# Attention and FP4 FFN layer on eight cores: other instruction orders in both parts, eight weight jobs during the folding, and the first FFN row prepared within the attention part

### What does this kernel compute?

```python
# x: 32 x 2048 x 1024; per layer:
def attn(x, Wq, Wk, Wv):                    # x is a layernormed row
    q, k, v = x @ Wq.T, x @ Wk.T, x @ Wv.T
    fk = rfft(k); fk = fk / (abs(fk) + EPS)
    fq = rfft(q); fq = fq / (abs(fq) + EPS)
    fkv = cumsum(fk * rfft(v), axis=-2)     # along the sequence
    return x + irfft(fkv * conj(fq), n=D)
def fp4(x):                                 # blocks of 16 along the last dim
    scale = maximum(max(abs(xb)) / 6, 1e-12)
    return nearest_of(0, .5, 1, 1.5, 2, 3, 4, 6)(abs(xb / scale)) * sign(xb) * scale
def ffn(x, w_gate, w_up, w_down):           # 1024 -> 2816 -> 1024
    h = silu(fp4(x) @ fp4(w_gate).T) * (fp4(x) @ fp4(w_up).T)
    return fp4(h) @ fp4(w_down).T
x = x + attn(layernorm(x)); x = x + ffn(layernorm(x))
```

### Which lines change?

The memory of the quantiser's buffers moves, so that eight jobs can run during the folding; the up weights' jobs now come first and the other jobs one to a tile. TensorE's order in a tile of the attention part becomes k, q, v, cum, inverse, carry. The first FFN row is loaded, normalised, quantised and transposed within the last attention tiles, and its first chunk is multiplied ahead of the last inverse. The up weights lie in DRAM and SBUF chunk by chunk, and are loaded after the last V projection. In the FFN part statistics and normalisation run a row further ahead, the two halves of each quantisation stand apart with products between them, the addition to the residual comes an iteration later, and a fifth row buffer is there. PSF(n) is the PSUM buffer of chunk n.

```diff
+        qraw = [SA(f"qraw_{i}", [128, D]) for i in range(2)]
+        qn = SA("qn", [128, D], F16)
+        q16 = [SA(f"q16_{i}", [128, D], F16) for i in range(2)]
+        qT = [SA(f"qT_{i}", [128, 8, 128], F16) for i in range(2)]
...
-    NX = 4
-    xr = [SB2(f"xr_{i}", [128, D]) for i in range(NX)]
+    NX = 5
+
+    xr = [SB2(f"xr_{i}", [128, D]) for i in range(1, NX)]
+    xr = [SB2("xr_0", [128, D])] + xr
...
-    jobs = [("g", i, 0, D) for i in range(22)] + [("u", i, 0, D) for i in range(22)]
+    jobs = [("u", i, 0, D) for i in range(22)] + [("g", i, 0, D) for i in range(22)]
...
-    NEX = max(0, min(NT, NW - NT))
-    NI = max(NT + 3, NW - NEX)
+    NPRE = 8
 
     def jobs_of(i):
-        js = [2 * i, 2 * i + 1] if i < NEX else [NEX + i]
-        return [j for j in js if j < NW]
+        if i < 0:
+            return list(range(NPRE))
+        return [NPRE + i] if NPRE + i < NW else []
+
+
+    PRO = max(NT - 2, NW - NPRE + 2)
+    NI = max(NT + 3, PRO + 3)
...
+    def xrload(sp, t):
+        if t >= NX:
+            sp.wait_ge(s_out[t % NX], 16 * (t // NX))
+        sp.wait_ge(s_st[t % NXA], 16 * (t // NXA + 1))
+        sp.dma_start(xr[t % NX][:], h_x2[row(t):row(t) + 128, :]).then_inc(s_xr[t % NX], 16)
+
+    def xqtr(sp, t):
+        sp.wait_ge(s_xqz, 7 * t + 7)
+        if t >= 2:
+            sp.wait_ge(s_gu, NJ * (t - 1))
+        sp.dma_start_transpose(xqT[t % 2][:], xq[t % 2][:]).then_inc(s_xqT[t % 2], 16)
+
+
+    def wu_load(sp):
+        for j, (o, w) in enumerate(JCH):
+            sp.dma_start(WuT[:, 8 * o:8 * (o + w)], h_wuT[:, 8 * o:8 * (o + w)]).then_inc(s_wu[j], 16)
...
-        sp.wait_ge(s_v, NT)
-        sp.wait_ge(s_un, 2 * NT)
-        sp.wait_ge(s_xlT[(NT - 1) % 2], 16 * ((NT + 1) // 2))
-        for r in range(2):
-            sp.wait_ge(s_qst[r], 16 * NQST[r])
-        for t in range(min(NX - 1, NT)):
-            xload(t)
-        for j, (o, w) in enumerate(JCH):
-            sp.dma_start(WuT[:].rearrange("p (k n) -> p k n", k=8)[:, :, o:o + w],
-                         h_wuT.rearrange("p (k n) -> p k n", k=8)[:, :, o:o + w]).then_inc(s_wu[j], 16)
-        xT(0)
...
         for t in range(NT):
             if t + 1 < NT:
-                xT(t + 1)
+                xqtr(sp, t + 1)
+            if t + 3 < NT:
+                xrload(sp, t + 3)
             hT(t, 0)
             hT(t, 1)
             hT(t, 2)
-            if t + NX - 1 < NT:
-                xload(t + NX - 1)
...
+        stats2(g, 1)
         for t in range(NT):
-            if t + 1 < NT:
-                stats2(t + 1)
-            if t >= 1:
-                store(t - 1)
+            if t >= 2:
+                store(t - 2)
+            if t + 2 < NT:
+                stats2(g, t + 2)
+        store(NT - 2)
...
+        xnorm(s, 1)
         for t in range(NT):
-            silu(t, 0)
-            if t + 1 < NT:
-                xnorm(t + 1)
-            for j in range(1, NJ):
+            for j in range(NJ):
                 silu(t, j)
+                if j == 2 and t + 2 < NT:
+                    xnorm(s, t + 2)
...
-        xstats(0)
-        xquant_a(0)
-        for r in range(2):
-            v.wait_ge(s_qT[r], 16 * len(range(r, NW, 2)))
-        xquant_b(0)
+        xstats(v, 1)
         for t in range(NT):
-            nxt = t + 1 < NT
-            if nxt:
-                xstats(t + 1)
+            if t >= 2:
+                tail(t - 2)
+            if t + 1 < NT:
+                xquant_a(v, t + 1)
             hmul(t, 0)
-            if nxt:
-                xquant_a(t + 1)
+            if t + 1 < NT:
+                xquant_b(v, t + 1)
             hmul(t, 1)
-            if nxt:
-                xquant_b(t + 1)
+            if t + 2 < NT:
+                xstats(v, t + 2)
             hmul(t, 2)
-            hquant(t, 0)
+            hquant_a(t, 0)
             hmul(t, 3)
+            hquant_b(t, 0)
             hmul(t, 4)
-            hquant(t, 1)
+            hquant_a(t, 1)
             hmul(t, 5)
-            hquant(t, 2)
-            if t >= 1:
-                tail(t - 1)
+            hquant_b(t, 1)
+            hquant_a(t, 2)
+            hquant_b(t, 2)
+        tail(NT - 2)
...
+    def PSF(n):
+        return PSA[(n + NT + 2) % 3]
+
+    def gu(pe, t, j):
+        o, w = JCH[j]
+        n = NJ * t + j
+        r = t % 2
+        if j == 0:
+            pe.wait_ge(s_xqT[r], 16 * (t // 2 + 1))
+        if t == 0:
+            pe.wait_ge(s_wu[j], 16)
+        if n < 3:
+            pe.wait_ge(s_x2, NT - 2 + n)
+        else:
+            pe.wait_ge(s_h, n - 2)
+        for kk in range(8):
+            pe.matmul(PSF(n)[:, 0:w], xqT[r][:, kk, :],
+                      WgT[:, kk * DFF + o: kk * DFF + o + w],
+                      start=(kk == 0), stop=(kk == 7))
+            mm = pe.matmul(PSF(n)[:, 512:512 + w], xqT[r][:, kk, :],
+                           WuT[:, 8 * o + kk * w: 8 * o + (kk + 1) * w],
+                           start=(kk == 0), stop=(kk == 7))
+        mm.then_inc(s_gu, 1)
...
+                if t + j > 0 or PRO >= NT:
+                    gu(pe, t, j)
...
-                dst = h_wuT.rearrange("p (k n) -> p k n", k=8)[:, :, i * 128:(i + 1) * 128]
+                o, w = JCH[i * 128 // 512]
+                c = i * 128 - o
+                dst = h_wuT[:, 8 * o:8 * (o + w)].rearrange("p (k n) -> p k n", k=8)[:, :, c:c + 128]
...
-        xlT(0)
-        sp.wait_ge(s_gpe, 24)
         qload(0)
         qload(1)
+        xlT(0)
+        for j in range(NPRE):
+            qtrans(j)
+            qstore(j)
+            qload(j + 2)
+        sp.wait_ge(s_gpe, 24)
         prev = []
-        for i in range(NT + 1):
+        for i in range(NI):
             if i + 2 < NT:
                 xload(i + 2)
+            if i == PRO - 1:
+
+                for r in range(2):
+                    sp.wait_ge(s_qst[r], 16 * NQST[r])
+                xrload(sp, 0)
             cur = jobs_of(i)
             for j in prev:
                 qtrans(j)
@@ -550,20 +571,19 @@
                 xlT(i + 1)
             for j in prev:
                 qstore(j)
-            if i >= 1:
+            if i == PRO + 2:
+
+                sp.wait_ge(s_v, NT)
+                xrload(sp, 1)
+                xrload(sp, 2)
+                wu_load(sp)
+                xqtr(sp, 0)
...
+            if i == PRO:
+                stats2(g, 0)
...
+        for j in jobs_of(-1)[:2]:
+            wq_a(j)
+            wq_b(j)
+        lnstat(0)
+        for j in jobs_of(-1)[2:]:
+            wq_a(j)
+            wq_b(j)
         for i in range(NI):
             if 3 <= i < NT + 3:
                 x2(i - 3)
@@ -801,9 +837,11 @@
                 wmul(i - 1)
             for j in js[:1]:
                 wq_b(j)
-            for j in js[1:]:
-                wq_a(j)
-                wq_b(j)
+            if i == PRO:
+                xstats(v, 0)
+            if i == PRO + 1:
+                xquant_a(v, 0)
+                xquant_b(v, 0)
...
-            if 1 <= i <= NT:
-                cum(i - 1)
-            if i < NT:
                 if i >= 3:
                     pe.wait_ge(s_x2, i - 2)
                 proj(i, "v", PSA[(4 * i + 2) % 3], s_v)
             if 1 <= i <= NT:
-                carry(i - 1)
+                cum(i - 1)
+            if i == NT + 1 and PRO < NT:
+                gu(pe, 0, 0)
             if i >= 2:
                 pe.wait_ge(s_ek, min(i + 1, NT))
                 if i >= NT:
@@ -899,6 +936,8 @@
                     if i >= 3:
                         pe.wait_ge(s_x2, i - 2)
                 inverse(i - 2)
+            if 1 <= i <= NT:
+                carry(i - 1)
```

More of the change, by code:

```diff
@@ L122, in build @@
             mfs = [SP_(f"mfs_{r}", [128, D], I16) for r in range(4)]
[L123 to L126, removed]
         fv = [SA(f"fv_{r}", [128, D], F16) for r in range(2)]
@@ L239, in row @@
         return t * 128
-    def ffn_sync(sp):
[L243 to L253, removed]
+    def xrload(sp, t):
[11 more added lines that the diff above has]
+            sp.dma_start(WuT[:, 8 * o:8 * (o + w)], h_wuT[:, 8 * o:8 * (o + w)]).then_inc(s_wu[j], 16)
+    def ffn_sync(sp):
         def hT(t, m):
@@ L295, in ffn_sync, with stats2 @@
                 sp.wait_ge(s_out[i], 16 * n)
-    def ffn_gpsimd(g):
[L298 to L308, removed]
+    def stats2(g, t):
+        r = t % 2
+        g.wait_ge(s_bn2, 3 * t + 3)
+        if t >= 2:
+            g.wait_ge(s_xf, t - 1)
+        g.tensor_scalar(ve2[r][:], mv2[r][:, 1:2], 1e-5, None, ALU.add).then_inc(s_rs2, 1)
+        g.wait_ge(s_rs2, 3 * t + 1)
+        g.tensor_tensor(rs2[r][:], ve2[r][:], mhalf[:], ALU.pow).then_inc(s_rs2, 1)
+        g.wait_ge(s_rs2, 3 * t + 2)
+        g.tensor_scalar(nm2[r][:], mv2[r][:, 0:1], rs2[r][:], -1.0, ALU.mult,
+                        ALU.mult).then_inc(s_rs2, 1)
+    def ffn_gpsimd(g):
         def store(t):
@@ L312, in store, with xnorm @@
             g.dma_start(h_out[row(t):row(t) + 128, :], xr[t % NX][:]).then_inc(s_out[t % NX], 16)
```

(88 more changed lines are left out.)

### Where does the old version spend its time?

The page is one execution under the profiler, slowest core; times in us unless marked ns, Lnnn a source line. Parts: engine busy times, 40 slices in busy tenths (PEclk is TensorE's granted clock), DMA queues, the critical chain, the costliest instruction groups (busy, mean ns, idle before and its releaser), DMA issues.

```text
span 3277.4 us, 44159 instructions; the slowest of 8 cores (3263.3 to 3277.4 us)
## 1 busy us (share of the span) xinstructions
PE 2974.9 (91%) x13688; PEld 1353.3 (41%) x13688; DVE 2570.4 (78%) x3778; ACT 979.2 (30%) x1059; POOL 670.9 (20%) x778
## 2 busy tenths in 40 slices
PE   7888899989998885999999999999999999999998
PEld 2333344334443332444444444444444444444443
DVE  4478788777877785888888888888888888888886
ACT  2455555565565651111111111111111111111110
POOL 0355554454455540000000000000000000000000
PEclk9999988998899997999999999999999999999999
DMA  7356666677766556222222222222222222322221
GB/s 219 87 139 141 145 144 143 158 155 140 152 152 153 137 128 204 66 69 60 69 72 60 69 70 59 72 66 63 71 63 67 69 60 71 70 60 69 70 60 52
DMA packets 571433, 325.38 MB, mean 99 GB/s; under 512 B 519104, under 2 KB 525248, under 8 KB 570816
## 3 DMA queue, kind: packets, MB, share of 16 engines
q1 hardware_dynamic: 551616, 253.34, 35.5%
q0 software_dynamic: 18432, 67.12, 5.5%
q10 hardware_dynamic: 1152, 2.10, 0.2%
HBM read 127.96 MB, written 78.64 MB: 63 GB/s over the span
## 4 chain that ended last, share of the span: by engine, by line
DVE 49%; issue 22%; PE 18%; ACT 4%; POOL 3%; DVEq 2%; DMA 1%; SPq 1%; POOLq 0%; ACTq 0%
PE psa L833 7%; DVE hn L223 7%; PE psa L869 7%; DVE hbm L215 6%; DVE hf L376 4%; DVE hiv L221 3%; ACT xf L327 2%; DVE hn L230 2%; DVE hn L228 2%; DVE xbm L215 2%; DVE xr L393 2%; DVE qbm L215 2%; PE psa L822 2%; DVE w L763 2%; DVE wx L764 1%
## 5 line engine op out<-in xcount | busy, mean ns | idle before, releaser
L433 PE MATMUL psa<-wgT,xqT 128*128 128x512 f16 (+1 forms) x3072 | 1103.9, 367 | 148.5 <-DVE hf L376 121.0
L436 PE MATMUL psa<-wuT_sb,xqT 128*128 128x512 f16 (+1 forms) x3072 | 1100.5, 367 | 0.0
L451 PE MATMUL psd<-wdT_sb,hqT 128*128 128x512 f16 x2816 | 619.7, 380 | 5.1 <-DMA hqT<-hq 5.1
L336 ACT ACTIVATE sil<-psa 128x512 f32<-128x512 f32 (+1 forms) x384 | 208.7, 557 | 1312.8 <-PE psa L436 1311.9
L433 PEld LDWEIGHTS psa<-wgT,xqT 128*128 128x128 f16 x3072 | 304.2, 99 | 497.0 <-issue 198.9
L436 PEld LDWEIGHTS psa<-wuT_sb,xqT 128*128 128x128 f16 x3072 | 304.2, 99 | 318.6 <-issue 21.0
L451 PEld LDWEIGHTS psd<-wdT_sb,hqT 128*128 128x128 f16 x2816 | 275.7, 98 | 325.4 <-issue 7.6
L312 POOL DMA_DIRECT2D out<-xr x64 | 40.2, 628 | 1800.4 <-DVE xr L393 1770.2
L376 DVE TENSOR_TENSOR hf<-sil,psa 128x512 f32<-128x512 f32 (+1 forms) x384 | 239.2, 637 | 26.3 <-ACT sil L336 25.5
L869 PE MATMUL psa<-a,wT 128*128 128x512 f16 x1024 | 253.9, 405 | 1.9 <-DMA wT<-w 1.9
L833 PE MATMUL psa<-g_v,xlnT 128*128 128x512 f16 x1024 | 249.3, 400 | 0.0
(11 more groups left out here) (81 smaller groups left out, 3245.0 us busy)
## 6 DMA issues: line engine op xcount, KB each, us to landing
x<-x SPq DMA_DIRECT2D x64, 512.0 KB, 6.6
x2spill<-x POOLq DMA_DIRECT2D x64, 512.0 KB, 5.8
xr<-x2spill SPq DMA_DIRECT2D x64, 512.0 KB, 3.2
out<-xr POOLq DMA_DIRECT2D x64, 512.0 KB, 3.0
qraw<-wg SPq DMA_DIRECT2D x22, 512.0 KB, 5.1
qraw<-wu SPq DMA_DIRECT2D x22, 512.0 KB, 6.1
qraw<-wd SPq DMA_DIRECT2D x16, 512.0 KB, 5.4
wuT<-qT SPq DMA_DIRECT2D x22, 256.0 KB, 2.9
```

What stands on the lines that cost most here:

```text
L336: s.activation(sil[n % 3][:, 0:w], PSA[n % 3][:, 0:w], ACT.Silu).then_inc(s_sil, 1)
L433: pe.matmul(PSA[n % 3][:, 0:w], xqT[r][:, kk, :], WgT[:, kk * DFF + o: kk * DFF + o + w], start=(kk == 0), stop=(kk == 7))
L436: mm = pe.matmul(PSA[n % 3][:, 512:512 + w], xqT[r][:, kk, :], WuT[:, kk * DFF + o: kk * DFF + o + w], start=(kk == 0), stop=(kk == 7))
L451: mm = pe.matmul(PSD[:, hh * 512:(hh + 1) * 512], hqT[r][:, gk, :], WdT[:, gk * D + hh * 512: gk * D + (hh + 1) * 512], start=(gk == 0), s ...
```

### How long did it take before?

| | |
|---|---|
| median of 3 runs (lowest to highest) | 3284.41 us (3274.21 to 3284.44) |
| the profiled execution's own time; its span | 3278.92 us; 3277.4 us |
| folding, first matmul of tile 0 | to 113.6 us |
| attention part | to about 1248 us |
| FFN part | from 1275 us to the end |
| busy share of the span | TensorE 91%, VectorE 78%, ScalarE 30%, GpSimd 20% |
| granted TensorE clock, 280 to 400 us; 400 to 600 us; 2000 to 3000 us | 1.00; 0.85; 0.99 |
| chain that ended last, share of the span | VectorE 49%, issue 22%, TensorE 18% |

### Did it help?

The kernel now needs 7.9% less time.

The changed kernel takes 3021.49 us (median of 4 runs, 3017.89 to 3023.98) against 3282.82 us before (4 runs, 3274.21 to 3284.44). The ratio is 0.921, 95% interval 0.919 to 0.923.

The account below looks back on a forecast made before the run. The prediction saw VectorE and TensorE waiting on each other in the FFN, and TensorE waiting for wmul before the carry in attention. 3284 - 99 (FFN) - 55 (attention) - 19 (handover) - 3 (start) = 3108; predicted 3110 us, 3050 to 3205.

Parts of the forecast that it names:

- FFN, 99 us forecast: FFN part: statistics a row earlier and quantiser halves spread between products save 1.6 us for 62 rows, 99 us.
- way to slower: FFN part: denser matmuls pull the granted clock from 0.99 to 0.85, 33.5 us a row, 3372 us; slower 0.06.
- Attention, 55 us forecast: Attention part: the inverse ahead of the carry fills TensorE's wait for wmul, 1.5 us for 36 tiles, 55 us.
- the others, in which the clock was reduced: Attention tiles outside the 36 waiting ones: TensorE's clock was reduced, nothing waited, so they gain nothing.
- the next limit: Attention part: VectorE's own work, about 15.3 us of 17.0 a tile, bounds the gain to 1.5 us a tile.
- Start, 3 us gained forecast: Folding: eight jobs replace four doubled ones, about 7 us each to about 134 us, holding up first tiles; 3 us gained.
- Handover, 19 us forecast: Attention to FFN: up weight loads start some 20 us sooner, transposes still queue behind them; 19 us of 27.5 idle gained.

### Why was the prediction wrong: right mechanisms, sizes read from one core, and a limit that wasn't there?

The change made the kernel 261 us faster, 3283 to 3021 us. The prediction was faster by 174 us, to 3110 us with 3050 as its lower end. What took it out of that range are its two largest terms, both too small: attention by 57 us and FFN by 46, on the core read; start and handover, too favourable by 18 and 6, gave 24 back. Two changes of order carry the gain. In the FFN part the statistics and the normalisation of a row are made a row ahead, so that VectorE doesn't wait for them; with these put back alone, the cores whose clock was about 1.00 in the attention part (called undisturbed here) ended at 3124 to 3137 us instead of 3008 to 3022, and VectorE waited 146.9 us for the normalised row as before. In the attention part the inverse stands ahead of the carry, so that TensorE has work while VectorE makes the product that the carry waits for; with TensorE's whole order of before undisturbed cores ended at 3112 to 3118 us, with a wait of 95.7 us ahead of 45 carries; with the inverse ahead of the carry as the only change to that, they ended at 2984 to 2990.

- **FFN, 99 us forecast, 144.6 measured.** The mechanism held: TensorE's 119.8 us of waiting for hf, the product that VectorE makes of gate and up, fell to none. The term was mis-sized. It let TensorE's row of 30.9 us fall by at most that wait, 1.9 us each in 62 rows, and counted 1.6; after the change a row takes 28.5 us, 2.4 less. The 1.9 is a mean of two kinds of rows. In most rows TensorE waited 2.2 to 2.6 us. But behind 17 of its 58 waits (core 6, 1400 to 3200 us) some eight matmuls followed one another at 0.43 us instead of 0.22, the 1.2 GHz level, and then the next row's wait was shorter, 0.54 to 1.03 us, while the rows mostly still came every 30.9 us. Core 6 of the kernel before, two rows, the second wait 30.92 us after the first:

```profile
2325.92 0.38 PE L433 MATMUL psa<-wgT,xqT 128*128 128x512 f16 x1 [2.23 <-DVE hf L376]
...
2326.37 0.63 PE L433 MATMUL psa<-wgT,xqT 128*128 128x512 f16 x1
2326.80 0.63 PE L436 MATMUL psa<-wuT_sb,xqT 128*128 128x512 f16 x1
...
2356.84 0.38 PE L433 MATMUL psa<-wgT,xqT 128*128 128x512 f16 x1 [0.56 <-DVE hf L376]
```

  The slower matmuls were counted as TensorE's work (936 us busy in 1000, or 28.9 us a row), but they only filled the wait; after the change the granted clock is 1.00 instead of 0.99 and 997.86 us of 1000 are busy. The prediction had the right number beside it, 28.5 us of matmuls a row, in its way to slower, and did not use it here. Of the 2.4 us a row the early statistics are 1.9 (30.4 us with them put back). Which of the other FFN changes the remaining 0.5 us belong to was not taken apart; with the early statistics kept, joining the quantiser's halves again changed nothing (3008 to 3015 us).

- **Attention, 55 us forecast, 112 measured on the core read.** Two steps failed. The first: 36 waiting tiles were counted, and the others, in which the clock was reduced, were to gain nothing. They were counted on the slowest core. TensorE's wait ahead of the carry (total, times, longest) in the kernel before, 240 to 1200 us, on core 5, then core 0 and core 6:

```profile
PE psd L858 <- DVE wx L764: 73.2, 36, 2.8
```

```profile
PE psd L858 <- DVE wx L764: 110.5, 53, 2.8
```

```profile
PE psd L858 <- DVE wx L764: 113.1, 54, 2.8
```

  Only cores 4 and 5 ran slowly there; on the other six nearly every tile waited. Below, the stretch from 400 to 600 us on core 5 and on core 6 (busy time of TensorE, weight loads, VectorE, ScalarE and GpSimd; then granted clock, DMA share and GB/s): with a clock of 0.85 TensorE's stretched matmuls fill the wait, with 0.99 it stands idle for 24.6 us.

```profile
400.00:600.00 200.00, 196.95 (x781) 81.93 (x779) 163.92 (x232) 116.89 (x103) 99.25 (x94) 0.85 0.68 148
```

```profile
400.00:600.00 200.00, 175.44 (x796) 76.86 (x794) 159.30 (x236) 120.09 (x105) 103.53 (x95) 0.99 0.62 153
```

  Both did nearly as much in that time (781 and 796 matmuls), so the core that was read hid a third of the wait. After the change core 5 had its full clock (1.00 from 400 to 600 us), which is why it gains 112 us where core 6 gains 99. The second: VectorE's own 15.3 us a tile were called the next limit. The tiles did come to 15.4 us, but by chance, not for that reason: with the cumulative product put back ahead of the V projection they took 14.9 us, close to TensorE's 14.7, and the kernel 3005.8 us, with undisturbed cores at 2984 to 2990. What kept them at 15.4 was the other half of the new order: the cumulative product behind the V projection starts VectorE's product for the carry later, and TensorE waited for it 36.7 us in 20 tiles.

- **Start, 3 us gained forecast, 15 us lost.** The eight quantiser jobs moved into the folding were costed as a chain of VectorE and GpSimd, 7 us each, to 134 us, and the hold-up of the first tiles behind them was named but given no price of its own. The 7 us were right where a job's load was there: such jobs followed one another at 6.8 us. What was left out is the queue that loads their weights: most loads are issued behind a transpose and a store of an earlier job, VectorE waited 16.95 us for one and 2.65 to 4.38 us for three others, and the jobs ended at 150 us. The second tile's statistics come after them on VectorE, so TensorE stood idle for 40.3 us. With the jobs in the first eight tiles instead, that idle time went, and the tiles took 21 us each: the kernel was no faster for it (undisturbed cores 3021 to 3030 us).

- **Handover, 19 us forecast, 13.4 measured.** The right queue was named. But the loads were to start some 20 us sooner, and in relation to the last V projection they start 11.7 us sooner (10.2 us after its start instead of 22.0); TensorE's wait for the transpose behind them fell from 27.50 to 11.37 us. And that VectorE's first FFN row would hold up the last attention tile was not named: there TensorE waits 10.63 us for VectorE's product, before 6.59, which takes 4.0 us back. This is read from the timelines; no run put the handover back.

- **The way to slower that was named**, a lower clock in the FFN part because of denser matmuls, didn't come: from 2000 to 3000 us on core 5 the granted clock rose from 0.99 to 1.00, the 2.4 GHz level, with TensorE busy for 99.8% of the time, and the mean clock of the whole kernel was 0.984 to 0.989 on every core in all four executions.

### What carries over to other kernels?

Where two engines wait on each other by turns, look for the op on the waiting side that can be issued ahead of the wait without being its input: one inverse moved ahead of a carry, and one row's statistics made a row earlier, were worth some 128 and 115 us here, while regrouping the same work around them was worth nothing or cost 25 us. Size such a wait on several cores and in rows at the full clock before sizing the gain: here stretches at a reduced clock showed too little waiting (73.2 us against 113.1; 0.56 us in a row against 2.23), for the slower matmuls filled it. And cost work that is moved to an idle stretch with its loads and its queue, not with its engines alone.

### What did the runs show of the hardware?

The reduced clock in the attention part lies between the two levels of 1.2 and 2.4 GHz and is not tied to a kernel. In the traces it came on the two cores of a pair together: cores 4 and 5 in the kernel before (0.85 from 400 to 600 us, the other six 0.98 to 0.99), none in the changed one, cores 0 and 1 with TensorE's order of before put back (0.82 from 240 to 400 us), cores 2 and 3 with the FFN statistics put back (0.87), and all four cores 0 to 3 with the jobs moved into the first eight tiles (0.84 to 0.85 from 400 to 600 us). In these traces it ended by about 1000 us, ahead of the FFN part, where matmuls are denser. From 440 to 540 us core 5 of the kernel before ran throughout at that clock: 0.81 was granted, and sixteen matmuls took 4.38 us each time instead of 3.62. None of that stretch ran at the 1.2 GHz level, so the 0.85 in the table of the kernel before isn't a mixture with 1.2 GHz. The Trainium skill, "TensorE: Matmul & The Clock Gate", section "Seeing it yourself", tells of a current limiter that lowers the clock of a whole die to 13/16 while three or more of its cores run dense matmuls. The size agrees (0.81 here), but here two cores of a die were often lowered without the other two (before, and with the FFN statistics put back), and in the changed kernel the densest stretch of all, the FFN part on eight cores, ran at 1.00. What sets it off stays open.

The 1.2 GHz level came behind some waits, in the FFN part of the kernel before behind some of 2.2 to 2.6 us, though not behind one of 3.61 us (1400 to 3200 us, core 6); with the FFN statistics put back, where that core's waits were 1.75 to 2.13 us, no matmul behind them ran at it (1400 to 3100 us).
